# Self attention rebuilt with per-head row tiles fed through DRAM and in-loop statistics, and the second cross attention's pre-pass and loop merged into one block

## The chip, the cores and the metric

The kernel runs on one core of one Trainium2 chip. The metric is the device time of one execution in microseconds (us); every input is in DRAM at the start and the output is in DRAM at the end. Everything is float32 except a mask in bfloat16.

## What is computed

Two decoder layers on `x` of shape (64, 128, 128). Six blocks follow each other, each with a residual and a layer norm:

```
x = LN(x + self_attention_0(x))            # stage a; along the FIRST axis (64), for each of 128 positions
x = LN(x + cross_attention_0(ctx, mask))   # stage b; 16 heads of 8, 77 context rows
x = LN(x + ffn_0(x))                       # stage c; mixture of experts
x = LN(x + linear_attention(x))            # stage d
x = LN(x + cross_attention_1(ctx))         # stage e; 16 heads of 64, 77 context rows
x = LN(x + routed_block(x))                # stage f
```

Self attention of stage a, for one position and head: `q` is x times an 8-column weight and serves as key too; the logit of (t, s) is `-(|q_t|^2 + |q_s|^2 - 2 q_t.q_s) / sqrt(8)`, softmax over s, times values, then an output projection with bias. Cross attention 1, for one batch row and head: softmax of `q.k / 8` times `v`, summed through the output weight. The kernel folds v's and the output's weight of a head into one 128x128 matrix, so that "VO" of a context row is 16 x 128 numbers, and folds q's and k's weights of a head into another 128x128 matrix `g`.

## The kernel before

The residual stream lives in SBUF as `X`, 128 positions on the partitions x 64 batch rows x 128. Each stage is a block: inside it every engine runs its own program, and engines meet by counting semaphores (`done(engine, sem, n)` waits for the count of step n); between blocks all engines meet at a barrier, and a block is left only when each of its programs, SP's waits for DMAs too, has ended. The helper `Steps` (L63) writes the software pipeline: a straight prologue, a hardware loop of `unroll` steps, a straight epilogue. The order of the code inside `step` is the order on the engine.

**Stage a** (`phase_a`, L169) runs 64 steps, unrolled by 2. A step takes two positions; partition = (position of the pair, one of 64 tokens). POOL copies the tile (L254), PE turns it (L313), ACT copies it out (L268). PE projects four times with a weight that repeats the 32 columns of a head group three times (L319), and ACT makes from it, in four instructions on 32 rows each, the operands `ka` and `y` with q and q squared (L273 to L278). To keep four heads of a group apart in one contraction of 128 rows, DVE (three copies, L405) and POOL (one, L245) multiply `y` with a 0/1 mask into `qb`. PE makes the scores of the group and position in one matmul of 256 columns, 8 in a step (L331). ACT takes the exponential (L283); PE multiplies with values and a column of ones (L343, 16 matmuls of 18 columns), DVE divides (L411, L415), PE turns the result (L350), ACT copies it (L288), PE projects it (L357), DVE adds bias and residual (L422, L425) into `xa`. SP stores `xa` eight steps at a time to the DRAM tensor `sums` (L230) and loads it back in the other layout into `X` (L233). Then `row_stats` (L114) takes 64 `bn_stats` over `X`, `norm_rows` (L130) turns them into mean and reciprocal deviation, and stage b starts. SP's weight loads for stages b to d (`later`, L225) follow x in the same queue.

**Stage v** (`phase_v`, L1380) makes VO for all 4,928 context rows before stage e: 16 small matmuls for the folded weight (L1408), copies by ACT (L1427), then 39 chunks of 128 rows: four matmuls of 512 columns (L1420), two copies by ACT (L1433), two by DVE (L1443), one store to DRAM (L1401). The last chunk stores 67 rows. SP then waits for all four rings of stores (L1403), the block ends, and `norm_rows` runs for stage e. **Stage e** (`phase_e`, L1446) clears a buffer, makes `g` with 16 matmuls (L1517) and four ACT copies (L1605), and runs 64 steps, one for each batch row: PE turns x (L1550), makes keys (L1541), scores (L1528), turns the probabilities (L1561) and multiplies with VO (L1572), which SP loads for each step (L1484).

Of the code around the functions below, this matters:

```
def done(eng, sem, n, per=1):
...
    eng.wait_ge(sem, n * per + per)
...
        for n in range(-self.ahead, start):
            body(n, n % u)
        with eng.Fori(0, turns) as i:
            for k in range(u):
                body(i * u + start + k, k)
        for n in range(start + u * turns, self.count + self.behind):
            body(n, n % u)
```

## Time and profile before

| what | value |
|---|---|
| median of 3 runs | 2393.38 us (2393.01 to 2395.54) |
| the profiled execution | 2394.59 us, its span 2392.8 us |
| PE busy | 2090.4 us (87%) |
| DVE / ACT / POOL busy | 1498.9 (63%) / 1177.4 (49%) / 840.1 us (35%) |
| stage a, first to last instruction of its loop work | 6.8 to 379.2 us |
| from there to stage b's first work | to 414.4 us |
| stage v | 1441.1 to 1585.3 us |
| from there to stage e's first turned tile | to 1620.0 us |
| stage e | to 2145 us |
| kernel's instructions (all engines) | 47175 |

A span is what the profiler saw from first to last instruction; the execution's own time is 1.8 us longer. PE is the busiest engine, but an average over six stages says little on one stage, so the rows are read by stretch.

### The profile page before, as it was taken

Reading aid. Unit: us, or ns where it says so; the run is one execution under the profiler, and the core shown is the slowest. Engines: PE = TensorE matmul, PEld = TensorE weight load, DVE = VectorE, ACT = ScalarE, POOL = GpSimd, SP = SyncE. Lnnn points to the kernel's source line nnn. Section 1 sums busy time; section 2 is a strip of 40 time slices with the busy share of each in tenths; the row PEclk is TensorE's granted clock in tenths of the full one; section 3 lists DMA queues with packets and bytes.
Section 4 is the critical chain, followed back from the end, with each engine's and each line's share of the span. In section 5 each row is a group of like instructions: output and inputs, shape, how many; then the busy total and the mean of one; then the engine's idle time right before and its main releaser. Section 6 shows DMA issues by size and latency. Waiting matters only on the chain. (4 is left out here: it accounts for less than half of the span.)

```text
span 2392.8 us, 47175 instructions
## 1 busy us (share of the span) xinstructions
PE 2090.4 (87%) x15299; PEld 1443.6 (60%) x15299; DVE 1498.9 (63%) x3032; ACT 1177.4 (49%) x2251; POOL 840.1 (35%) x742
## 2 busy tenths in 40 slices
PE   6999993899998899999998999958999999972763
PEld 5777772566666444444443774427888888861542
DVE  4666665899997355544443893324666666656575
ACT  4666661688887333333333663324555555542223
POOL 1222221566665233333333440002444444434120
PEclk9999996799999899999999999978999999995776
DMA  8121121100000331111110005742322322211002
GB/s 184 18 35 18 18 35 31 43 8 7 7 8 1 99 120 71 59 48 71 71 71 36 0 1 209 302 172 60 88 85 79 88 78 86 87 51 41 1 1 71
DMA packets 140463, 152.98 MB, mean 64 GB/s; under 512 B 6620, under 2 KB 128476, under 8 KB 130780
## 3 DMA queue, kind: packets, MB, share of 16 engines
q1 hardware_dynamic: 139820, 151.54, 20.9%
q8 instruction: 36, 0.59, 0.1%
q10 hardware_dynamic: 576, 0.59, 0.1%
q14 instruction: 31, 0.25, 0.0%
HBM read 103.06 MB, written 49.05 MB: 64 GB/s over the span
## 5 line engine op out<-in xcount | busy, mean ns | idle before, releaser
L1504 POOL TENSOR_TENSOR e_pn<-e_p,e_rc 128x1232 f32<-128x1232 f32 x64 | 219.3, 3427 | 229.7 <-DVE e_rc L1678 229.7
L827 POOL TENSOR_TENSOR c_gu<-c_tb,c_sg 128x512 f32<-128x512 f32 x128 | 161.8, 1264 | 331.5 <-PE c_ps_y L872 166.2
L961 ACT ACTIVATE c_sg<-c_ps_a 128x512 f32<-128x512 f32 x160 | 95.5, 597 | 239.1 <-PE c_ps_b L857 238.9
L405 DVE TENSOR_SCALAR a_qb<-a_y,w_a_mask 128x512 f32<-128x512 f32 x192 | 137.2, 767 | 109.5 <-ACT a_y L278 109.5
L1631 ACT ACTIVATE e_pT<-e_ps_t 128x512 f32<-128x512 f32 (+1 forms) x192 | 100.0, 523 | 165.5 <-PE e_ps_t L1561 165.5
L1572 PE MATMUL e_ps_y<-e_vo,e_pT 128*128 128x128 f32 x1280 | 173.8, 275 | 2.8 <-DVE X L1683 1.8
L1675 DVE TENSOR_REDUCE e_rs<-e_p 128x16 f32<-128x1232 f32 x64 | 91.9, 1436 | 134.0 <-ACT e_p L1624 134.0
L1541 PE MATMUL e_ps_k<-cT,e_g 128*128 (+1 forms) x1024 | 171.4, 301 | 5.0 <-ACT e_kk L1618 5.0
L648 ACT ACTIVATE b_pT<-b_ps_t 77x512 f32<-77x512 f32 x256 | 144.8, 590 | 61.1 <-PE b_ps_t L580 56.4
L856 PE MATMUL c_ps_a<-c_h,w_c_w 128*128 128x512 f32 x320 | 166.8, 603 | 0.0
L857 PE MATMUL c_ps_b<-c_h,w_c_w 128*128 128x512 f32 x320 | 164.3, 595 | 0.0
L872 PE MATMUL c_ps_y<-c_gu,w_c_w 128*128 128x512 f32 x320 | 163.4, 593 | 0.5 <-POOL c_gu L827 0.5
L1572 PEld LDWEIGHTS e_ps_y<-e_vo,e_pT 128*128 128x128 f32 x1280 | 158.9, 192 | 3.6 <-issue 3.6
L245 POOL TENSOR_TENSOR a_qb<-a_y,w_a_mask 128x512 f32<-128x512 f32 x64 | 66.5, 1039 | 264.0 <-ACT a_y L278 255.7
L1528 PE MATMUL e_ps_s<-e_kk,e_xT 128*128 128x308 f32 x512 | 149.2, 433 | 8.2 <-ACT e_kk L1618 8.2
L1541 PEld LDWEIGHTS e_ps_k<-cT,e_g 128*128 128x128 f32 x1024 | 145.7, 195 | 8.7 <-ACT e_kk L1618 8.5
L580 PE MATMUL b_ps_t<-identity,b_p 128*77 128x128 f32 x1024 | 149.0, 279 | 0.8 <-ACT b_pT L648 0.7
L1035 DVE TENSOR_TENSOR c_tb<-c_ps_b,c_cb 128x512 f32<-128x512 f32 x128 | 88.1, 688 | 96.1 <-PE c_ps_b L857 95.3
L520 POOL TENSOR_TENSOR b_p<-b_p,b_rc 128x1232 f32<-128x1232 f32 x64 | 143.9, 2249 | 11.5 <-DVE b_rc L691 11.5
L1618 ACT ACTIVATE e_kk<-e_ps_k 128x462 f32<-128x462 f32 (+1 forms) x192 | 98.5, 513 | 92.5 <-PE e_ps_k L1541 92.5
L1420 PE MATMUL v_ps<-v_wvo,cT 128*128 128x512 f32 (+1 forms) x312 | 137.0, 602 | 0.7 <-ACT v_wvo L1427 0.7
L580 PEld LDWEIGHTS b_ps_t<-identity,b_p 128*77 128x77 f32 x1024 | 119.0, 150 | 29.0 <-issue 26.4
(378 smaller groups left out, 4573.6 us busy)
## 6 DMA issues: line engine op xcount, KB each, us to landing
e_vo<-vo_dram SPq DMA_DIRECT2D x64, 640.0 KB, 4.5
vo_dram<-v_vb SPq DMA_DIRECT2D x38, 1024.0 KB, 3.9
c_cb<-cb_dram SPq DMA_DIRECT2D x32, 1024.0 KB, 5.7
sums_dram<-a_xa SPq DMA_DIRECT2D x16, 256.0 KB, 3.5
X<-sums_dram SPq DMA_DIRECT2D x8, 512.0 KB, 7.6
out_dram<-X SPq DMA_DIRECT2D x8, 512.0 KB, 4.5
CTX<-ctx_dram SPq DMA_DIRECT2D x1, 2464.0 KB
b_ct<-ctxT_dram SPq DMA_DIRECT2D x32, 77.0 KB, 1.9
```

What stands on the lines that cost most here:

```text
L405: last = nc.vector.tensor_scalar(qb[:, s, :, h, :], y[:, s], st.w["a_mask"][:, h:h + 1], None, ALU.mult)
L520: nc.gpsimd.tensor_tensor(p[:, s], p[:, s], rc[:, s % 2].unsqueeze(2).to_broadcast([S, H, SC]), ALU.mult).then_inc(pn_sb, 1)
L580: last = nc.tensor.transpose(ps_t[:, j % 2, S * g:S * g + S], p[:, s, 4 * g + j, :], st.ident[:])
L648: nc.scalar.activation(pT[0:SC, s % 2, j].rearrange("p g q -> p (g q)"), ps_t[:, j % 2, :], ACT.Copy).then_inc(t_sb, 1)
L827: nc.gpsimd.tensor_tensor(gu[:, i % GR, :], tb[:, i % 2, :], sg[:, q, :], ALU.mult).then_inc(gp_sb, 1)
L856: nc.tensor.matmul(ps_a[:, bank, :], w1, rhs, start=True, stop=True)
L857: nc.tensor.matmul(ps_b[:, bank, :], w2, rhs, start=True, stop=True).then_inc(sem, 1)
L872: nc.tensor.matmul(ps_y[:, s, :], st.w["c_w2"][:, SEQ[i], :], gu[:, i % GR, :], start=i == 0, stop=i == U - 1).then_inc(y_ps, 1)
L1504: nc.gpsimd.tensor_tensor(pn[:, s % 2, 0:SC, :], p[:, s % 2].rearrange("p h k -> p k h"), rc[:, s % 2].unsqueeze(1).to_broadcast([S, SC, H ...
L1528: last = nc.tensor.matmul(ps_s[:, i, 0:4 * SC], xT[:, s, :], kk[:, s // 2, 4 * i:4 * i + 4, s % 2, :], start=True, stop=True)
L1541: last = nc.tensor.matmul(ps_k[:, (h - a) * 2 * SC:(h - a + 1) * 2 * SC], g[:, 8 * (s % 2) + h, :], pair, start=True, stop=True)
L1572: last = nc.tensor.matmul(ps_y[:, 0:D], pT[:, s % 2, j, :], vo[:, s, j, :], start=j == 0, stop=j == PC - 1)
```

## The change

Stage a. The host passes `x` already paired, once by partition (`x`) and once turned (`xT`), so POOL's copy, PE's turn and ACT's copy go. The queries of four steps (a chunk) come from one matmul of 512 columns, their squares' sums over a head's 8 columns, times -1/2, from a second. ACT copies both to SBUF, SP stores them to the DRAM tensor `qk`, and SP loads them back into `ka` and `qa` so that each head of a group has a row tile of its own at partitions 0, 32, 64 and 96: 8 rows of q, one of the half squares, one of ones. Scores are then 32 matmuls of 10 rows x 64 columns in a step, each in its own tile of the array (four row positions, two column positions). The bias is added by POOL ahead of time; DVE takes `bn_stats` of each finished step, and the statistics are transposed into `MEAN` and `RSTD` by two matmuls at the end, so `row_stats` and `norm_rows` before stage b go. The loop is unrolled by 8. The last store is split in two halves of four steps. The DRAM tensor `sums` has the position first.

Stages v and e share one block: the normalization's small operations run at its start, both sets of 16 small matmuls run at its start, the VO chunks follow, and stage e's steps follow those with no barrier. SP waits before a VO load of the straight steps only for the chunks that it reads. The four head weights arrive by one DMA into `EW`, whose space `kk` and `pT` take over.

```
     N = S // 2
-    plan = Steps(N, 2, 2, 3)
+    CH = 4
+    CT = CH * 128
...
+            chunk_in(xq, xq_in, 0)
+            chunk_in(xv, xv_in, 0)
+            chunk_in(xq, xq_in, 1)
+            sp.dma_start(xa[:, 0:FIRST, :], dram["x"][:, 0:FIRST, :]).then_inc(first_in, 16)
+            for c in range(C):
+                slot = c % 2
+                if c >= 2:
+                    sp.wait_ge(k_in[slot], KIN * (c // 2))
+                sp.wait_ge(q_sb, 8 * c + 8)
+                sp.dma_start(dram["qk"][slot, 0:D], qT[:, slot, :]).then_inc(q_st[slot], 16)
+                if c + 2 < C:
+                    sp.wait_ge(q_ps, 4 * c + 4)
+                    chunk_in(xq, xq_in, c + 2)
+                sp.wait_ge(a_sb, 4 * c + 4)
+                sp.dma_start(dram["qk"][slot, D:D + H], aT[:, slot, :]).then_inc(q_st[slot], 16)
+                if c == 0:
+                    sp.dma_start(xa[:, FIRST:N, :], dram["x"][:, FIRST:N, :]).then_inc(landed, 16)
+                sp.wait_ge(q_st[slot], 32 * (c // 2 + 1))
+                if c >= 2:
+                    sp.wait_ge(s_ps, 8 * CH * (c - 1))
+                else:
+                    sp.wait_ge(ones, 4)
+                for r in range(R):
+                    q_src = dram["qk"][slot, 32 * r:32 * r + 32].rearrange("(g d) t -> d g t", d=HD)
+                    a_src = dram["qk"][slot, D + G * r:D + G * r + G].unsqueeze(0)
+                    sp.dma_start(ka[32 * r:32 * r + HD, slot], q_src).then_inc(k_in[slot], 16)
+                    sp.dma_start(ka[32 * r + HD:32 * r + HD + 1, slot], a_src).then_inc(k_in[slot], 16)
+                    sp.dma_start(qa[32 * r:32 * r + HD, slot], q_src).then_inc(k_in[slot], 16)
+                    sp.dma_start(qa[32 * r + HD + 1:32 * r + HD + 2, slot], a_src).then_inc(k_in[slot], 16)
+                if c >= 1:
+                    if c >= 2:
+                        sp.wait_ge(v_ps, CH * (c - 1))
+                    chunk_in(xv, xv_in, c)
+                if c == 1:
+                    for dst, src in later:
+                        sp.dma_start(dst, src).then_inc(later_in, 16)
...
+            def bias(n):
...
+                nc.gpsimd.tensor_tensor(xa[:, n, :], xa[:, n, :], st.w["a_outb"][:], ALU.add).then_inc(xb_sb, 1)
...
+            def q_rows(n, s):
+                slot = s // CH
+                act.wait_ge(q_ps, n + 12)
+                if not isinstance(n, int) or n >= 0:
+                    act.wait_ge(q_st[slot], 4 * n + (32 - 16 * slot))
+                    act.wait_ge(a_ps, n + 8)
+                nc.scalar.activation(qT[:, slot, :], ps_q[:], ACT.Copy).then_inc(q_sb, 4)
+                nc.scalar.activation(sq[:], ps_q[:], ACT.Square).then_inc(q_sb, 4)
+
+            def a_rows(n, s):
+                slot = s // CH
+                act.wait_ge(a_ps, n + 11)
+                nc.scalar.activation(aT[:, slot, :], ps_q[0:H, :], ACT.Copy).then_inc(a_sb, 4)
...
+            def queries(n, s):
+                slot = s // CH
+                if not isinstance(n, int) or n >= -4:
+                    pe.wait_ge(a_sb, n + 8)
+                pe.wait_ge(xq_in[slot], 2 * n + (32 - 8 * slot))
+                nc.tensor.matmul(ps_q[:], st.w["a_wq"][:], xq[:, slot, :], start=True, stop=True).then_inc(q_ps, 4)
+
+            def squares(n, s):
+                pe.wait_ge(q_sb, 2 * n + 22)
+                nc.tensor.matmul(ps_q[0:H, :], st.w["a_half"][:], sq[:], start=True, stop=True).then_inc(a_ps, 4)
+
+            def values(n, s):
+                done(pe, v_sb, n - 1)
+                i, slot = s % CH, s // CH
+                pe.wait_ge(xv_in[slot], 2 * n + (16 - 8 * slot - 2 * i))
+                nc.tensor.matmul(ps_v[:, 0:128], xv[:, slot, 128 * i:128 * i + 128], val[:], start=True, stop=True).then_inc(v_ps, 1)
+
+            def scores(n, s):
+                i, slot = s % CH, s // CH
+                if i == 0:
+                    pe.wait_ge(k_in[slot], (KIN // 8) * n + (KIN - (KIN // 2) * slot))
+                done(pe, p_sb, n - 1)
+                done(pe, oT_sb, n - 4)
                 for g in range(G):
-                    last = nc.tensor.matmul(ps_q[:, g, :], st.w["a_wq3"][:, g, :], xT[:, s, :], start=True, stop=True)
-                last.then_inc(q_ps, 1)
-                done(pe, v_sb, n - 1)
-                nc.tensor.matmul(ps_v[:, 0:128], xT[:, s, :], val[:], start=True, stop=True).then_inc(v_ps, 1)
-
-            def scores(n, s):
-                done(pe, ka_sb, n)
-                done(pe, qb_sb, n)
-                done(pe, ql_sb, n)
-                done(pe, p_sb, n - 1)
-                for g in range(G):
-                    for j in range(2):
-                        last = nc.tensor.matmul(
-                            ps_s[64 * j:64 * j + 64, g // 2, 256 * (g % 2):256 * (g % 2) + 256],
-                            ka[:, s, g, 64 * j:64 * j + 64], qb[:, s, g, :, 64 * j:64 * j + 64],
-                            start=True, stop=True)
-                last.then_inc(s_ps, 1)
+                    for r in range(R):
+                        for j in range(2):
+                            at = slice(128 * i + 64 * j, 128 * i + 64 * j + 64)
+                            last = nc.tensor.matmul(ps_s[64 * j:64 * j + 64, r, 64 * g:64 * g + 64],
+                                                    ka[32 * r:32 * r + KR, slot, g, at], qa[32 * r:32 * r + KR, slot, g, at],
+                                                    start=True, stop=True)
+                            if g == G - 1:
+                                last.then_inc(s_ps, 1)
 
...
             def step(n, s):
                 if plan.has(n + 1):
-                    project(n + 1, 1 - s)
+                    values(n + 1, (s + 1) % 8)
+                if s % CH == 0 and plan.has(n + 8):
+                    queries(n, s)
+                if s % CH == 1 and plan.has(n + 8):
+                    squares(n, s)
                 if plan.has(n):
                     scores(n, s)
-                if plan.has(n - 2):
-                    turn_back(n - 2, s)
-                if plan.has(n + 2):
-                    turn(n + 2, s)
+                if plan.has(n - 3):
+                    turn_back(n - 3, (s - 3) % 8)
                 if plan.has(n - 1):
-                    attend(n - 1, 1 - s)
-                if plan.has(n - 2):
-                    output(n - 2, s)
+                    attend(n - 1, (s - 1) % 8)
+                if plan.has(n - 3):
+                    output(n - 3, (s - 3) % 8)
...
             def residual(n, s):
                 done(dve, out_ps, n)
-                done(dve, r_sb, n - 1)
-                nc.vector.tensor_tensor(ob[:], ps_out[:, 0:128], st.w["a_outb"][:], ALU.add).then_inc(ob_sb, 1)
-                done(dve, ob_sb, n)
-                done(dve, x_sb, n)
-                nc.vector.tensor_tensor(xa[:, n, :], ob[:], xa[:, n, :], ALU.add).then_inc(r_sb, 1)
+                done(dve, xb_sb, n)
+                nc.vector.tensor_tensor(xa[:, n, :], ps_out[:, 0:128], xa[:, n, :], ALU.add).then_inc(r_sb, 1)
+                done(dve, r_sb, n)
+                nc.vector.bn_stats(st.STATS[:, n, :], xa[:, n, :]).then_inc(st_sb, 1)
...
+        wqT, wkT, wvT, wo = (st.EW[0:DK, H * D * i:H * D * i + H * D].rearrange("p (h d) -> p h d", h=H) for i in range(4))
+        kk = st.EW[:, 0:4 * H * SC].rearrange("p (a h w k) -> p a h w k", a=2, h=H, w=2)
+        pT = st.EW[:, 4 * H * SC:4 * H * SC + 2 * PC * S].rearrange("p (a j q) -> p a j q", a=2, j=PC)
...
             for m in range(VCHUNKS):
                 sp.wait_ge(va_sb, 2 * m + 2)
                 sp.wait_ge(vd_sb, 2 * m + 2)
-                sp.dma_start(dram["vo"][H * VC * m:H * (VC * m + stored(m)), :].rearrange("(k h) e -> k (h e)", h=H), vb[0:stored(m), m % RING, :]).then_inc(gone[m % RING], 16)
-            for r in range(RING):
-                sp.wait_ge(gone[r], 16 * len(range(r, VCHUNKS, RING)))
+                sp.dma_start(dram["vo"][H * VC * m:H * (VC * m + stored(m)), :].rearrange("(k h) e -> k (h e)", h=H),
+                             vb[0:stored(m), m % RING, :]).then_inc(gone[m % RING], 16)
+
+            def rows_of(n, s):
+                upto = min((n * SC + SCP - 1) // VC + 1, VCHUNKS) if isinstance(n, int) else VCHUNKS
+                for r in range(RING):
+                    if len(range(r, upto, RING)):
+                        sp.wait_ge(gone[r], 16 * len(range(r, upto, RING)))
+                done(sp, y_ps, n - 4)
+                src = dram["vo"][bass.ds(n * SC * H, 128 * PC), :].rearrange("(c p) e -> p c e", p=128)
+                sp.dma_start(vo[:, s], src).then_inc(vo_in[s], 16)
...
-                last = nc.tensor.matmul(ps[:, 0, h // 4, D * (h % 4):D * (h % 4) + D], st.w["e_wvT"][:, h, :],
-                                        st.w["e_wo"][:, h, :], start=True, stop=True)
+                last = nc.tensor.matmul(ps[:, 4 + h // 4, D * (h % 4):D * (h % 4) + D], wvT[:, h, :],
+                                        wo[:, h, :], start=True, stop=True)
                 if h % 4 == 3:
                     last.then_inc(w_ps, 1)
+            for h in range(H):
+                last = nc.tensor.matmul(ps_s[:, h // 4, D * (h % 4):D * (h % 4) + D], wkT[:, h, :],
+                                        wqT[:, h, :], start=True, stop=True)
+                if h % 4 == 3:
+                    last.then_inc(g_ps, 1)
             pe.wait_ge(w_sb, 4)
...
+            pe.wait_ge(g_sb, 4)
...
+                    nc.tensor.matmul(ps[0:rows(m), 4 * (m % 2) + j, :], st.cT[:, VC * m:VC * m + rows(m)],
+                                     wvo[:, 512 * j:512 * j + 512], start=True, stop=True).then_inc(v_ps, 1)
+            pe.wait_ge(va_sb, 2 * VCHUNKS)
+            pe.wait_ge(vd_sb, 2 * VCHUNKS)
...
-                phase_a(nc, st, dram["x"], sums, second + later)
-                row_stats(nc, st)
-                norm_rows(nc, st, "norm_b")
+                phase_a(nc, st, dram, second + later)
                 phase_b(nc, st, dram)
...
+            st.EW = held.enter_context(nc.sbuf_tensor("EW", [128, 4 * H * D], F32))
+            last = [(st.EW[0:DK, :], dram["heads"])]
...
             phase_d(nc, st, dram)
-            phase_v(nc, st, dram)
-            norm_rows(nc, st, "norm_e")
             phase_e(nc, st, dram)
```

Three places in the order of instructions. The first is PE in stage a's hardware loop. Before, one of the two steps of a turn reads so (`a_ps_q` projection, `a_ps_v` values, `a_ps_s` scores, `a_ps_av` probabilities times values, `a_ps_oT` and `a_ps_x` turns, `a_ps_out` output):

```order
L319 MATMUL a_ps_q<-a_xT,w_a_wq 128x128 x4
L322 MATMUL a_ps_v<-a_val,a_xT 128x128
L331 MATMUL a_ps_s<-a_qb,a_ka 64x256 x8
L350 MATMUL a_ps_oT<-identity,a_o 128x128
L60 REGISTER_ALU
L313 MATMUL a_ps_x<-identity,a_x 128x128
L343 MATMUL a_ps_av<-a_vbd,a_p 64x18 x16
L357 MATMUL a_ps_out<-w_a_outw,a_oT 64x128 x4
```

Now one of the eight steps of a turn, the one that carries a chunk's second projection:

```order
L357 MATMUL a_ps_v<-a_val,a_xv 128x128
L350 REGISTER_ALU
L351 MATMUL a_ps_q<-a_sq,w_a_half 16x512
L369 MATMUL a_ps_s<-a_qa,a_ka 64x64 x32
L389 MATMUL a_ps_s<-identity,a_o 128x128
L381 MATMUL a_ps_av<-a_vbd,a_p 64x18 x16
L396 MATMUL a_ps_out<-w_a_outw,a_oT 64x128 x4
```

Four projections and one turn left every step; a projection or the squares' sum stands in two steps of four; the eight score matmuls became 32 small ones. The second place is SP, which feeds these tiles, for the third chunk (`later` loads stand just ahead of it):

```order
L253 DMA w_d_bo<-d_bo_dram 128x128
L227 DMA qk_dram<-a_qT 128x512 [waits a_q_sb,a_k_in0]
L204 DMA a_xq<-xT_dram 128x512 [waits a_q_ps]
L232 DMA qk_dram<-a_aT 16x512 [waits a_a_sb]
L243 DMA a_ka<-qk_dram 8x4x512 [waits a_s_ps,a_q_st0]
L244 DMA a_ka<-qk_dram 1x2048
L245 DMA a_qa<-qk_dram 8x4x512
L246 DMA a_qa<-qk_dram 1x2048
```

The last four stand four times for a chunk, then one load of `xv`. None of this was there before. The third place is PE at the start of the VO pass:

```order
L1405 UNCONDITIONAL_BRANCH
L1408 MATMUL v_ps<-w_e_wo,w_e_wvT 128x128 x16
L1420 MATMUL v_ps<-v_wvo,cT 128x512 x152
L1420 MATMUL v_ps<-v_wvo,cT 64x512 x4
L1385 UNCONDITIONAL_BRANCH
L1514 UNCONDITIONAL_BRANCH
L1517 MATMUL e_ps_s<-w_e_wqT,w_e_wkT 128x128 x16
L1550 MATMUL e_ps_t<-identity,e_xs 128x128 x2
```

```order
L1524 UNCONDITIONAL_BRANCH
L1527 MATMUL e_ps<-EW 128x128 x16
L1532 MATMUL e_ps<-EW 128x128 x16
L1545 MATMUL e_ps<-e_wvo,cT 128x512 x152
L1545 MATMUL e_ps<-e_wvo,cT 64x512 x4
L1577 MATMUL e_ps<-identity,e_xs 128x128 x2
```

The 16 matmuls for `g` moved ahead of the 156 large ones, and the branches between them, where the blocks met, are gone.

## Rows read from the trace of the kernel before

**Rows 1.** Busy time by stretch (window, sum, engines with counts, granted clock, DMA share, GB/s).

```profile
60.00:320.00 260.00, 252.27 (x3226) 185.63 (x3224) 176.11 (x471) 176.10 (x332) 69.69 (x95) 1.00 0.17 24
...
1500.00:1584.00 84.00, 84.00 (x197) 36.57 (x195) 33.86 (x49) 29.00 (x49) 0.00 (x0) 1.00 0.75 308
1585.00:1612.00 27.00, 0.00 (x0) 0.00 (x0) 2.48 (x11) 1.54 (x2) 0.00 (x0) 0.58 0.05 20
1620.00:1630.00 10.00, 7.76 (x26) 6.18 (x26) 0.95 (x3) 2.75 (x7) 0.87 (x3) 0.50 0.32 77
```

**Rows 2.** Timeline of PE over one step of stage a (start, busy, what, count).

```profile
196.26 1.95 PE L331 MATMUL a_ps_s<-a_qb,a_ka 128*64 128x256 f32 x16
198.14 0.33 PE L350 MATMUL a_ps_oT<-identity,a_o 128*128 128x128 f32 x1
198.51 1.11 PE L343 MATMUL a_ps_av<-a_vbd,a_p 128*64 128x18 f32 x32
199.70 0.66 PE L357 MATMUL a_ps_out<-w_a_outw,a_oT 128*64 128x128 f32 x8
200.32 1.15 PE L319 MATMUL a_ps_q<-a_xT,w_a_wq 128*128 128x128 f32 x8
201.31 0.39 PE L322 MATMUL a_ps_v<-a_val,a_xT 128*128 128x128 f32 x2
201.63 1.95 PE L331 MATMUL a_ps_s<-a_qb,a_ka 128*64 128x256 f32 x16
```

**Rows 3.** Timeline of PE: the scores of steps 2 and 62 of 0 to 63.

```profile
37.09 1.95 PE L331 MATMUL a_ps_s<-a_qb,a_ka 128*64 128x256 f32 x16
366.45 1.95 PE L331 MATMUL a_ps_s<-a_qb,a_ka 128*64 128x256 f32 x16
```

**Rows 4.** Timeline of PE in stage b: tiled matmuls and what follows each.

```profile
519.71 0.80 PE L570 MATMUL b_ps_s<-b_kbd,b_xT 32*128 32x308 f32 x8
520.44 1.10 PE L580 MATMUL b_ps_t<-identity,b_p 128*77 128x128 f32 x8
521.47 1.08 PE L589 MATMUL b_ps_o<-b_pT,b_vpad 128*32 128x128 f32 x32
```

**Rows 5.** Page, part 3: the queue that brings PE its instructions.

```profile
q8 instruction: 36, 0.59, 0.1%
```

**Rows 6.** DMA issues by tensors: count, KB each, us to landing.

```profile
vo_dram<-v_vb SPq DMA_DIRECT2D x38, 1024.0 KB, 3.9
sums_dram<-a_xa SPq DMA_DIRECT2D x16, 256.0 KB, 3.5
X<-sums_dram SPq DMA_DIRECT2D x8, 512.0 KB, 7.6
cb_dram<-c_cts SPq DMA_DIRECT2D x16, 16.0 KB, 1.4
identity<-ident_dram SPq DMA_DIRECT2D x1, 64.0 KB, 2.9
```

**Rows 7.** SP's issue of one small load, by line: ns min/median/max.

```profile
L485 SPq DMA_DIRECT2D b_ct<-ctxT_dram x32: 327/333/436, 414.8 to 713.5; - x32
```

**Rows 8.** Timeline from the end of stage a to stage b.

```profile
378.87 0.29 DVE L425 TENSOR_TENSOR a_xa<-a_ob,a_xa 128x128 f32<-128x128 f32 x1
...
392.78 3.32 DVE L126 BATCH_NORM_STATS2 STATS<-X  x14 [13.62 <-PEq L50]
414.44 1.00 POOL L503 MEMSET b_vpad<- 128x1088 f32 x1 [44.60 <-POOLq L50]
```

**Rows 9.** What SP waited for after stage v's last store.

```profile
SPq L1403 <- DMA vo_dram<-v_vb: 21.7, 1, 21.7
```

**Rows 10.** Timeline of PE: stage v's start and stage e's start.

```profile
1441.08 5.74 PE L1408 MATMUL v_ps<-w_e_wo,w_e_wvT 64*128 64x128 f32 x32 [2.08 <-PEq L50]
1619.97 0.69 PE L1550 MATMUL e_ps_t<-identity,e_xs 128*128 128x128 f32 x2 [0.69 <-ACT e_g L1605]
1634.33 3.75 PE L1528 MATMUL e_ps_s<-e_kk,e_xT 128*128 128x308 f32 x8 [0.52 <-ACT e_kk L1618]
```

406 lines of the change are left out of this document (202 added, 204 removed).

## The prediction

> **What bounds the kernel now.** I first cut the busy times into stretches. In stage a PE works 252 of 260 us at the full granted clock (1.00, 2.4 GHz), DVE and ACT 176 each [rows 1]: PE's own instructions set its step. In stage v PE is busy all 84 us. Between them PE does nothing at all for 27 us, and it starts stage e at the lower clock, 0.50 [rows 1]. So I read three things: one step of stage a piece by piece, the hand-over from a to b, and the one from v to e.
>
> A step of stage a takes (366.45 - 37.09) / 60 = 5.49 us [rows 3]. Its pieces from start to start [rows 2]: scores 1.88 (196.26 to 198.14), two turns 0.37, probabilities times values 1.19, output 0.62, projections 0.99, values 0.32; together 5.37, the rest goes to the loop's end. Counts show that a float32 matmul is two PE instructions, each with its weight load: 8 score matmuls are x16.
>
> From the last residual, 379.2, to stage b's first work, 414.4, pass 35.3 us: storing and reloading the last tiles until 392.8 less an entry, then 64 `bn_stats`, a normalization block and barriers [rows 8]. From stage v's last copy, about 1585.2, to stage e's first turn, 1619.97, pass 34.8 us [rows 10]; 21.7 of them SP waits for the last store of VO [rows 9].
>
> **The change part by part.**
>
> *Step of stage a.* The 0.99 of projections and half of the turns, 0.18, go. A chunk's two matmuls of 512 columns come: stage v's instructions take 84 / 197 = 0.43 us each [rows 1], two per matmul, so 1.7 us in four steps or 0.43 a step. Without scores the step is 5.49 - 1.88 - 0.99 - 0.18 + 0.43 = 2.87 us. The scores become 64 pairs of load and matmul of 64 columns. No row has 10 rows x 64 columns. By columns alone one takes 0.43 x 64 / 512 = 53 ns, and eight tiles that overlapped perfectly would need 64 x 53 / 8 = 0.4 us: the lower end. The upper end is no overlap: projections of 128 columns take 0.99 / 8 = 124 ns each [rows 2], half of that for 64 columns is 62 ns, or 4.0 us. The nearest rows are those that alternate tiles: probabilities times values, also 64 columns of weights, at 1.11 / 32 = 35 ns a pair [rows 2], and stage b's matmuls in four column tiles at 1.08 / 32 = 34 ns [rows 4], though alone each needs 107. There the pair itself is the limit, not its columns. I take 34 ns: 2.2 us, a step of 5.05, and -0.44 x 62 = **-27 us**.
>
> Do row tiles overlap as well? Stage b's four, of 308 columns, take (520.44 - 519.71) / 8 = 91 ns each [rows 4] against 256 alone, so yes.
>
> DVE loses three of its masked copies, POOL all masking, ACT four of six copies of q; each step gets less work than the 176 of 260 us of [rows 1], so neither takes over. The exponential of a step must end before the next scores; after scores PE still has 0.2 + 1.19 + 0.62 + 0.32 = 2.3 us of other work, and the path there (turn, ACT's copy, exponential of 1 us) is near 1.9: covered with 0.4 to spare.
>
> *The feed.* For a chunk SP issues 16 tile loads and some five other DMAs at 0.33 us [rows 7], 7 us, waits about 3.5 for stores [rows 6] and 3 for the last landing: 13.5 us, under four steps, 20.2. I cost it at nothing; if that cover went, PE would wait at every fourth step.
>
> *Start of stage a.* Before, scores run as if step 0 began at 37.09 - 2 x 5.49 = 26.1. Now the first queries come at about 14 (the same loads and folded weights, longer fills); two matmuls of 512 columns at the low clock (1.7 each), ACT's copies (1.8) and a store (3.5) bring 23, SP's issues 28. But 3.7 MB of x are issued ahead in the same queue, at about 20; at the 308 GB/s of [rows 1] they need 12 us, and the tiles land near 35. The first step at the low clock costs another 4 to 5: as if step 0 began at 40. **+14 us**, between +5 (no queueing) and +24. The 5.6 MB of weights for later stages then stand ahead of the third chunk: 18 us from 45 on, store, issues and landing 12 more, so 77, where the chunk is needed at 80. Hidden, barely.
>
> *Loop turns.* The queue for PE's instructions moved 36 packets of 16 KB [rows 5]. The program's order has some 8,950 PE instructions (64 bytes each, 0.57 MB), so every packet was fetched once and no loop was fetched again; the longest body has 548. The new body has about 1,756, or 110 KB, and jumps back five times. If each jump waits for one fetch, it costs from 1.4 (a DMA of 16 KB) to 2.9 us (64 KB) [rows 6]: 0 to 15 in all. I take **+7 us**.
>
> *From a to b.* Statistics leave the path: they stand in the loop, where DVE has room, and the final small operations, near 7 us, lie beside the DMAs. What stays is issue and landing of a half-size store, 0.9 + 3.5, its way back, between 2.9 (64 KB) and 7.6 (512 KB) [rows 6], taken as 3.8 since it moves whole rows of 32 KB, and 1.7 to leave and enter a block (392.8 less the last landing at 391.1). 9.9 instead of 35.3: **-25 us**; bounds -28 and -21.
>
> *From v to e.* Barriers, normalization, `g` and the wait for the store all stood between [rows 9, 10]; 1.3 us remain: -33.5. Stage e's start, 14.4 us from 1619.97 to 1634.33, and its first scores of 3.75 ran at 0.50 [rows 1, 10]; at full clock 8 and 2.3: -8 (bounds 0, -9). The 16 matmuls for `g` now delay stage v: 5.7 us at the low clock [rows 10], 2.9 at the full: +4. The first VO load queues behind the slow last store, 21.7 + 4.5; stage e needs it 24 us after stage v: +2 (0 to 8). Together **-35.5 us**.
>
> **Sum:** -27 + 14 + 7 - 25 - 35.5 = -66.5 against the profiled execution's 2394.6 (span 2392.8), which is 1.2 above the median of the runs: about **2327 us** as a median.
>
> **The rivals.**
>
> 1. *No overlap of the small matmuls* (the slower side). Place: the scores. For it: no row has so few rows and columns at once. Against it: [rows 2, 4]. Price: 4.0 instead of 2.2 us, +111, so 2438. It decides from 2.2 + 66.5 / 62 = 3.3 us a step, 51 ns a pair.
>
> 2. *Pairs go faster than 34 ns.* Weight loads here go to four row positions; stage b's row tiles overlap 256 / 91 = 2.8-fold, which would give 64 x 53 / 2.8 = 1.2 us. At 1.7, midway to 2.2, the time is 31 us less, 2296. The Trainium skill (TensorE: Matmul & The Clock Gate, "Wait — 56ns, not 53.3ns?") puts the least spacing of matmuls near 25 ns however few their columns; 64 of them would be 1.6 us, and the time 2290.
>
> 3. *Every block of the loop's code is waited for.* Seven blocks, five times, at 1.4 to 2.9 us: 49 to 102, about 68 more than my 7: 2395. Against it: a body of 548 ran without refetching [rows 5], and seven blocks could arrive while 40 us of steps run. The Trainium skill (Runtime: NRT & Kernel Launch, "Instruction fetch mechanics") says that PE's instruction memory is a queue of 16 KiB blocks, 128 KiB long, and that a jump out of its window must wait for a fetch; by it the new body would just miss fitting and each jump would stall. No row here has a body that long.
>
> 4. *The feed is late.* If the 16 loads, to 8 or fewer partitions, land one after another at 1.4 us [rows 6], a chunk needs 22 + 3.5, 26 us; the step becomes 6.5 and the time 2417. Against it: loads of stage v's size flow at 308 GB/s.
>
> 5. *The clock falls.* PE's granted clock is 1.00 where it is busy 97% and 0.50 at 78% [rows 1]. If tiny matmuls do not hold it, a step that is nearly all PE goes from 5.05 towards 9 us: + 3.9 x 62, some 2570.
>
> **How the numbers follow.** Forecast 0.55, rivals 0.20 (2), 0.09 (1), 0.06 (3), 0.06 (4), 0.04 (5). The forecast's own bounds (start +10, jumps +8, third chunk +10, hand-overs +10; fewer on the other side) reach 2300 to 2360. With rival 2 and most of 3 the range is 2285 to 2385; 1, 4 and 5, 0.19, stay out. The measurement tells 0.2%, some 5 us, from no change. Slower is 1, 4, 5 less their mildest forms: 0.15; same 0.03; faster 0.82.
>
> **What would show it.** Right: scores' piece near 2.2 us and a step near 5.0; first scores near 35; no wait for the tile loads at later chunks; near 10 us from the last residual to stage b; stage e's first turn within 2 us of stage v's last copy at clock 1.00; about 52 instruction packets if no loop is fetched again, 35 more if each turn is. Wrong: a score piece over 3.3 us, a clock under 1.00 in the loop, or waits on DMA every fourth step.

## The result, and the profile of the changed kernel

The changed kernel takes **2488.08 us** (median of 4 runs, 2484.77 to 2496.05) against 2393.2 before: ratio 1.040, 95% interval 1.037 to 1.043, so 95 us slower. The prediction said 2327, and 2385 at most. Rival 5 (the clock falls) came true, and a part of rival 3 (code is waited for), beside a cost that no case named, a wait of 1.2 us in every step, and 14 us of waits for the second and third chunk, where the forecast's bounds had 10 for the third.

Stage a first: windows of core 0 (window, sum, busy PE, PEld, DVE, ACT, POOL with counts, recorded clock, DMA share, GB/s).

```profile
100.00:150.00 50.00, 41.90 (x753) 29.52 (x753) 11.05 (x46) 11.81 (x20) 3.17 (x7) 0.64 0.28 53
...
300.00:350.00 50.00, 39.23 (x719) 29.56 (x713) 11.75 (x49) 10.09 (x18) 3.17 (x7) 0.50 0.23 42
```

Before, PE was busy 252 of 260 us at clock 1.00 [rows 1]. Now it is busy 39 to 42 of 50 at 0.64 and 0.50. The timeline of PE over one step and the next one's scores:

```profile
202.86 0.95 PE L369 MATMUL a_ps_s<-a_qa,a_ka 10*64 10x64 f32 x64
203.74 0.33 PE L389 MATMUL a_ps_s<-identity,a_o 128*128 128x128 f32 x1
204.00 1.11 PE L381 MATMUL a_ps_av<-a_vbd,a_p 128*64 128x18 f32 x32
206.29 1.07 PE L396 MATMUL a_ps_out<-w_a_outw,a_oT 128*64 128x128 f32 x8 [1.18 <-DVE a_xa L457]
207.29 0.80 PE L357 MATMUL a_ps_v<-a_val,a_xv 128*128 128x128 f32 x2
208.02 1.28 PE L369 MATMUL a_ps_s<-a_qa,a_ka 10*64 10x64 f32 x64
209.23 0.47 PE L389 MATMUL a_ps_s<-identity,a_o 128*128 128x128 f32 x1
```

Two things are to be seen. The durations give the speed of PE: probabilities times values (L381) takes 1.11 us at the full clock (as in [rows 2]) and 1.90 at the half, 1.2 GHz; it is 1.90 or more in 57 of 64 steps, and this step is one of the 7. And PE stands 1.18 us before the output projection. The step that begins here at 208.02 ends at 214.49: 6.47 us. PE's waits between 30 and 540 us (what waited, on whom: us in total, times, longest):

```profile
PE a_ps_out L396 <- DVE a_xa L457: 68.6, 59, 1.2
PE a_ps_v L357 <- DMA a_xv<-xT_dram: 13.9, 2, 8.9
PE a_ps_v L357 <- issue: 13.6, 5, 2.8
...
PE a_ps_s L369 <- issue: 11.7, 6, 3.2
```

The output of tile n-3 overwrites the bank of the output of n-4, so it waits for DVE's residual (L457) of n-4. DVE's timeline in that step shows why that is late:

```profile
205.23 0.59 DVE L440 COPY a_vbd<-a_ps_v 64x128 f32<-64x128 f32 x2 [5.13 <-PE a_ps_av L381]
205.85 0.29 DVE L457 TENSOR_TENSOR a_xa<-a_ps_out,a_xa 128x128 f32 x1
```

DVE had been idle for 5.13 us. In its program the copy of the values stands ahead of the residual, and that copy waits until PE has ended L381. The residual, ready since the step before, is queued behind it.

The loop's jump, a timeline of PE, and the page's row of instruction fetches:

```profile
160.25 0.79 PE L357 MATMUL a_ps_v<-a_val,a_xv 128*128 128x128 f32 x2 [2.76 <-issue]
160.83 1.91 PE L347 MATMUL a_ps_q<-a_xq,w_a_wq 128*128 128x512 f32 x2
162.68 0.51 PE L369 MATMUL a_ps_s<-a_qa,a_ka 10*64 10x64 f32 x15
165.48 1.07 PE L369 MATMUL a_ps_s<-a_qa,a_ka 10*64 10x64 f32 x49 [2.30 <-issue]
```
```profile
q8 instruction: 98, 1.61, 0.3%
```

Each of the five jumps brings two or so such pauses, together 25.3 us (13.6 + 11.7), and the queue moved 98 packets, 46 more than the 52 that the prediction gave a program in which no loop is fetched again.

The start and the end of stage a (PE's first scores; then the last residual and the first work of stage b):

```profile
40.19 1.28 PE L369 MATMUL a_ps_s<-a_qa,a_ka 10*64 10x64 f32 x64 [11.91 <-DMA a_qa<-qk_dram]
```
```profile
527.30 0.29 DVE L457 TENSOR_TENSOR a_xa<-a_ps_out,a_xa 128x128 f32<-128x128 f32 x1 [1.27 <-PE a_ps_out L396]
...
539.93 0.36 SPq L542 DMA_DIRECT2D b_ct<-ctxT_dram  x1
```

From the last residual to stage b pass 12.6 us (35.3 before). At the other hand-over stage e's first turn follows stage v's last matmul after 1.12 us, and its first scores run at the full clock, 2.36 us against 3.75 in [rows 10]:

```profile
1715.44 0.50 PE L1577 MATMUL e_ps<-identity,e_xs 128*128 128x128 f32 x2 [1.12 <-DVE e_xs L1724]
...
1725.09 2.36 PE L1555 MATMUL e_ps<-EW,e_xT 128*128 128x308 f32 x8 [0.52 <-ACT EW L1654]
```

**The ledger.** Start: 40.2 instead of 26.1, +14. From the first scores to the last, 515.85, 475.7 us for 63 steps where before 63 x 5.49 = 345.9: +130, of which 25 are pauses for code, 14 waits for the values' columns of the second and third chunk, and 91 the steps themselves, 6.93 on average. From the last scores to the last residual: 11.5 us where it was about 7, +4.5. To stage b: -23. Stages v and e: -31.5, by the first run below. The sum, +94, is the 95 measured.

### The profile page after: what moved, and what is told of

Its sections match the earlier page's. It is cut to its first block and busy times, and to the rows that moved or that the text cites. A ratio compares the mean times of both kernels' runs of the same rounds, so it can differ in the third digit from the quotient of the medians.

```text
span 2484.5 us, 51315 instructions
## 1 busy us (share of the span) xinstructions
PE 2125.8 (86%) x17863; PEld 1462.0 (59%) x17863; DVE 1354.8 (55%) x2781; ACT 1041.9 (42%) x1975; POOL 779.4 (31%) x682
## 5 line engine op out<-in xcount | busy, mean ns | idle before, releaser
L440 DVE COPY a_vbd<-a_ps_v 64x128 f32<-64x128 f32 x128 | 37.0, 289 | 386.7 <-PE a_ps_av L381 372.6
L1599 PE MATMUL e_ps<-e_vo,EW 128*128 128x128 f32 x1280 | 173.8, 275 | 2.8 <-DVE X L1747 1.8
L1568 PE MATMUL e_ps<-cT,e_g 128*128 (+1 forms) x1024 | 166.8, 296 | 5.2 <-ACT EW L1654 5.2
L1667 ACT ACTIVATE EW<-e_ps 128x512 f32<-128x512 f32 (+1 forms) x192 | 99.9, 522 | 166.9 <-PE e_ps L1588 166.9
L1599 PEld LDWEIGHTS e_ps<-e_vo,EW 128*128 128x128 f32 x1280 | 158.9, 192 | 3.6 <-issue 3.6
L279 POOL TENSOR_TENSOR a_xa<-a_xa,w_a_outb 128x128 f32 (+1 forms) x64 | 28.6, 454 | 411.2 <-ACT a_p L313 408.8
L1555 PE MATMUL e_ps<-EW,e_xT 128*128 128x308 f32 x512 | 149.3, 433 | 8.3 <-ACT EW L1654 8.3
L1568 PEld LDWEIGHTS e_ps<-cT,e_g 128*128 128x128 f32 x1024 | 141.9, 191 | 8.1 <-ACT EW L1654 7.9
L1545 PE MATMUL e_ps<-e_wvo,cT 128*128 128x512 f32 (+1 forms) x312 | 136.2, 599 | 0.9 <-DVE e_g L1708 0.9
L1654 ACT ACTIVATE EW<-e_ps 128x462 f32<-128x462 f32 (+1 forms) x192 | 98.7, 514 | 86.5 <-PE e_ps L1568 86.5
```

The source lines that it names most:

```text
L1545: nc.tensor.matmul(ps[0:rows(m), 4 * (m % 2) + j, :], st.cT[:, VC * m:VC * m + rows(m)], wvo[:, 512 * j:512 * j + 512], start=True, stop=T ...
L1555: last = nc.tensor.matmul(ps_s[:, i, 0:4 * SC], xT[:, s, :], kk[:, s // 2, 4 * i:4 * i + 4, s % 2, :], start=True, stop=True)
L1568: last = nc.tensor.matmul(ps_k[:, (h - a) * 2 * SC:(h - a + 1) * 2 * SC], g[:, 8 * (s % 2) + h, :], pair, start=True, stop=True)
L1599: last = nc.tensor.matmul(ps_y[:, 0:D], pT[:, s % 2, j, :], vo[:, s, j, :], start=j == 0, stop=j == PC - 1)
```

## Experiments

Each ratio is to the kernel before, measured beside it. "Full" is the number of steps, in the one execution that was profiled, in which L381 took about 1.11 us rather than 1.90, of those whose records stand in one row of the timeline (32 of them, 64 in the run with this piece twice).

| run | median us | ratio (95%) | full |
|---|---|---|---|
| the changed kernel | 2488.1 | 1.040 (1.037 to 1.043) | 7 of 64 |
| v and e alone | 2363.2 | 0.987 (0.985 to 0.989) | all |
| residual first | 2412.5 | 1.007 (1.004 to 1.009) | 1 of 59 |
| filled wait | 2487.3 | 1.040 (1.037 to 1.043) | 19 of 63 |
| residual first, written out | 2388.3 | 0.998 (0.997 to 0.999) | 4 of 61 |
| 512 columns added, loop | 2373.1 | 0.991 (0.990 to 0.993) | 49 of 62 |
| the same, 128 rows by 64 columns | 2377.7 | 0.994 (0.992 to 0.996) | 44 of 61 |
| the same, 10 rows by 64 columns | 2516.2 | 1.051 (1.050 to 1.053) | 0 of 60 |
| the same, 10 rows by 128 columns | 2524.6 | 1.054 (1.052 to 1.056) | 0 of 55 |
| probabilities times values twice | 2488.8 | 1.040 (1.038 to 1.042) | 12 of 57 |
| 512 columns added, residual not first | 2504.7 | 1.046 (1.044 to 1.048) | 46 of 58 |
| 512 columns, written out | 2351.5 | 0.982 (0.981 to 0.984) | 46 of 63 |
| 256 columns, written out | 2355.2 | 0.982 (0.979 to 0.985) | 38 of 62 |
| and weights behind chunk 4 | 2353.9 | 0.983 (0.980 to 0.985) | 51 of 63 |
| and weights in four parts | 2354.6 | 0.982 (0.980 to 0.985) | 43 of 63 |
| and two added matmuls at the end | **2341.8** | 0.977 (0.975 to 0.979) | 53 of 63 |

**1. Stages v and e alone.** The functions of the change from `phase_e` on, with the kernel before's `phase_a`, `row_stats` and normalization. Against the changed kernel:

```
-                phase_a(nc, st, dram, second + later)
+                phase_a(nc, st, dram["x"], dram["sums"], second + later)
+                row_stats(nc, st)
+                norm_rows(nc, st, "norm_b")
```

> The block of stages v and e alone, on the kernel before (stage a, its row statistics and its normalization block as before). Theory (stages v and e gave what the prediction said, and the loss is all in stage a): 35 us faster than before, 2358, and stage e's first turn at clock 1.00. Rival (the longer program, or the earlier VO loads, cost something in stages v and e): less than 20 us faster, 2373 or more. The difference to the changed kernel, 130 us by the theory, is then the price of the new stage a.

31.5 us faster. So the hand-over from v to e paid nearly what was forecast, and stage a with what follows costs 126.

**2. The residual first**, in DVE's step of stage a:

```
+                if plan.has(n - 4):
+                    residual(n - 4, (s - 4) % 8)
                 if plan.has(n + 1):
                     values(n + 1, (s + 1) % 8)
-                if plan.has(n - 4):
-                    residual(n - 4, (s - 4) % 8)
```

> The changed kernel with one edit: in DVE's step of stage a the residual add and its statistics stand ahead of the copies of the values. Theory 1 (PE's wait of 1.2 us a step for the residual is what leaves PE idle and lets the clock fall): the wait for the residual goes, the clock is 1.00 in the loop, a step is near 4.1 us plus some 5 us at each of five jumps, and stage a is 150 to 180 us shorter than in the changed kernel: 2310 to 2340. Theory 2 (the small matmuls do not hold the clock, whatever the wait): only 1.2 us a step go, 65 us in all, the clock stays at 0.50 to 0.60: about 2422. Theory 3 (DVE is late for another reason): no change, 2488.

Theory 2's number: 76 us less than the changed kernel, and the clock did not come back. PE's timeline and a window of that kernel:

```profile
119.55 1.29 PE L369 MATMUL a_ps_s<-a_qa,a_ka 10*64 10x64 f32 x64
120.77 0.47 PE L389 MATMUL a_ps_s<-identity,a_o 128*128 128x128 f32 x1
121.17 1.90 PE L381 MATMUL a_ps_av<-a_vbd,a_p 128*64 128x18 f32 x32
122.90 1.10 PE L396 MATMUL a_ps_out<-w_a_outw,a_oT 128*64 128x128 f32 x8
```
```profile
110.00:120.00 10.00, 10.00 (x222) 8.21 (x214) 3.36 (x14) 2.50 (x5) 0.90 (x2) 1.00 0.04 10
```

The wait is gone (a plain step is 5.1 us) and PE is busy 10.00 of 10 us, yet L381 takes 1.90. The window's recorded clock, 1.00, does not fit that: the same instructions take 1.11 us at 1.00 in [rows 1, 2]. From here on I read the speed from durations.

**3. The wait filled** with a matmul that nobody reads, in two of four steps:

```
+                if s % CH >= 2 and plan.has(n) and plan.has(n + 8):
+                    pe.wait_ge(a_sb, n + 12 - s % CH)
+                    nc.tensor.matmul(ps_q[:, 0:384], st.ident[:], st.ident[:].unsqueeze(1).to_broadcast([128, 3, 128]),
+                                     start=True, stop=True)
```

> The changed kernel, its order of DVE kept, with one more matmul of 384 columns into an unused bank behind probabilities times values in every step with the number 2 or 3 of 4, in the time in which PE waits for the residual; its result is not used. It adds 0.64 us of work at the full clock, 1.3 at the half. Theory 1 (idle time lets the clock fall): the clock rises above 0.6 in the loop and the kernel becomes faster although it works more, 2380 to 2450. Theory 2 (small matmuls do not hold the clock): the clock stays at 0.50 to 0.55, and the time is 2488 to 2500.

No change in time, but 19 steps at full speed instead of 7, behind the added matmuls. Neither number fits either theory well. The wait was filled in part only: PE still stood for the residual 33 times, 38.0 us in all, where it was 59 times and 68.6 us.

**4. Steps written out.** `Steps(N, 8, 4, 56, unroll=8)`: steps 8 to 55 one after another, no jump, on top of the residual first.

> The kernel with the residual first, and stage a's steps 8 to 55 written out one after another in place of a loop of 8 steps that jumps back five times. Theory (each jump waits for code: 4.5 to 6 us in two pieces): 20 to 28 us less than the kernel with the residual first, no step that is longer than its neighbours by a wait of issue, packets of PE's instructions near 120 as now or fewer. Rival (code that is fetched in line comes too slowly for 64 small matmuls a step, and PE waits for it in every step): no gain, or a loss of 20 us and more.

24 us less than with the loop, as the theory said: the price of the jumps. The page's row of instruction fetches and a window of it:

```profile
q8 instruction: 87, 1.43, 0.3%
```
```profile
200.00:210.00 10.00, 10.00 (x219) 8.31 (x214) 3.37 (x14) 2.38 (x4) 0.91 (x2) 0.50 0.27 67
```

No idle time, no jump, and half speed from 111 us on in all but a few steps. So idle time is not the only cause. What is left is what PE executes, and the next runs test that. The packets also price the refetching: this program writes out 32 steps more than the loop does, some 27 packets by 1,756 instructions of 64 bytes in eight steps (an estimate), so the changed kernel would need about 60 if nothing were fetched twice, and its 98 are 38 more, near the 35 of a body fetched again at each of five jumps.

**5. A wide matmul in every step.** With the residual first, in the loop:

```
+            def fill(n, s):
...
+                nc.tensor.matmul(ps_q[:, 0:512], st.ident[:],
+                                 st.ident[:].unsqueeze(1).to_broadcast([128, 4, 128]), start=True, stop=True)
+
             def step(n, s):
+                if plan.has(n):
+                    fill(n, s)
```

> The kernel with the residual first, and at the head of each of the 64 steps of stage a one more matmul of 512 columns against the identity into the bank of the queries, whose result nobody reads: 0.86 us of work at the full clock, 1.8 at the half. In the runs so far PE worked 10.00 of 10 us at half speed with the residual first, so idle time can not be the reason alone; the rare steps at full speed stood behind matmuls of 512 columns. Theory 1 (what holds the clock is wide matmuls, which the 64 small ones replaced): the pieces of a step run at full speed (probabilities times values 1.11 us, not 1.90), a turn of 8 steps takes 43 us instead of 51, and the kernel is 50 to 70 us faster than the one with the residual first, 2345 to 2365. Theory 2 (the low clock has to do with the short matmuls themselves, present or not beside wide ones): the pieces stay at half speed and the kernel is 64 x 1.8 us slower, 2525.

PE has more to do, and the kernel is 39 us faster. Its timeline, one step:

```profile
255.95 0.91 PE L369 MATMUL a_ps_s<-a_qa,a_ka 10*64 10x64 f32 x64
256.80 0.33 PE L389 MATMUL a_ps_s<-identity,a_o 128*128 128x128 f32 x1
257.05 1.11 PE L381 MATMUL a_ps_av<-a_vbd,a_p 128*64 128x18 f32 x32
258.01 0.64 PE L396 MATMUL a_ps_out<-w_a_outw,a_oT 128*64 128x128 f32 x8
258.57 1.13 PE L407 MATMUL a_ps_q<-identity 128*128 128x512 f32 x2
259.54 0.38 PE L357 MATMUL a_ps_v<-a_val,a_xv 128*128 128x128 f32 x2
259.85 0.91 PE L369 MATMUL a_ps_s<-a_qa,a_ka 10*64 10x64 f32 x64
```

3.90 us with the added matmul against 5.1 without. The slow steps that remain begin behind jumps and waits; the last seven begin behind a pause of 0.96 us and never got faster again.

**6. Which part of the array.** The added matmul of run 5 again, with smaller weights: `ps_q[0:64, 0:512]` from `st.ident[0:10, 0:64]`; from `st.ident[:, 0:64]`; and all of `ps_q` from `st.ident[0:10, :]`.

> The kernel with the residual first and an added matmul of 512 columns a step in the loop, but that matmul uses 10 rows and 64 columns of the array, the size of a score's, where the run before it used 128 by 128. PE's time in it is the same. Theory A (the length of the streams holds the clock, whatever part of the array they use): full speed in about as many steps as there, 2365 to 2385. Theory B (the part of the array at work counts): half speed, 2412 plus 64 x 1.8, 2500 to 2525.

> The added matmul of 512 columns a step in the loop, residual first, with 128 rows and 64 columns of the array. With 128 by 128 it gave full speed in 49 of 62 steps and 2373; with 10 rows by 64 columns half speed in all and 2516. If the rows in use decide: full speed in most steps, 2370 to 2385. If the product of rows and columns decides, half of the array may hold it in fewer steps: 2390 to 2450. If the columns decide: near 2516.

> The same with 10 rows and 128 columns of the array. If the rows decide (or the product, here a thirteenth of the array): half speed, 2505 to 2520. If the columns decide: full speed, 2370 to 2385.

Timelines of PE, of the run with 10 rows by 128 columns, then of the one with 128 rows by 64:

```profile
247.53 1.90 PE L381 MATMUL a_ps_av<-a_vbd,a_p 128*64 128x18 f32 x32
249.26 1.10 PE L396 MATMUL a_ps_out<-w_a_outw,a_oT 128*64 128x128 f32 x8
250.29 2.07 PE L407 MATMUL a_ps_q<-identity 10*128 10x512 f32 x2
```
```profile
254.10 1.11 PE L381 MATMUL a_ps_av<-a_vbd,a_p 128*64 128x18 f32 x32
255.06 0.64 PE L396 MATMUL a_ps_out<-w_a_outw,a_oT 128*64 128x128 f32 x8
255.52 1.02 PE L407 MATMUL a_ps_q<-identity 128*64 128x512 f32 x2
```

With 10 rows no step is at full speed, whether 64 or 128 columns are in use; with 128 rows 64 columns do nearly as well as 128. So the columns alone do not decide. The rows do, or the product of rows and columns: 128 by 64, half the product, held nearly as many steps, and 10 by 128, a thirteenth of it, none. With 10 rows the product is always small, so these four shapes don't separate the two. The scores use 10 rows.

**7. The control: as much time in small matmuls**, `for h in [*range(H), *range(H)]:` in the loop of L381, with the residual first.

> The control to the added wide matmul: the kernel with the residual first, and probabilities times values issued twice in each step (32 more small matmuls of 18 columns, the same results again): about the same time of PE as the wide one, 1.8 us at half speed. Theory 1 (wide matmuls hold the clock, and not PE's being busy): it stays at half speed, a step is 1.75 us longer, 2412 + 64 x 1.75 = 2524, and some 10 us more for code. Rival (any further work of that length would hold the clock): 2370 to 2390.

76 us slower than with the residual first alone, most steps at half speed, but 12 of 57 at full, so less slow than forecast. These matmuls use 128 rows and stream 18 columns each: some effect, far from that of one matmul of 512. So full rows alone are not enough either.

**8. Is the wait a cause too?** The wide matmul in the changed kernel, DVE's order kept.

> The changed kernel, DVE's order kept (so with the wait of 1.18 us for the residual), and the added matmul of 512 columns by 128 by 128 a step. Theory (the clock and the wait are two costs, each of its own): full speed in most steps, the wait stays at 1.2 us a step; against the same with the residual first (2373) 64 x 1.1 = 70 us more, 2440, and 45 us less than the changed kernel. Rival 1 (the wait is what makes the clock fall, after all): half speed, 2488 plus 64 x 1.8, about 2600. Rival 2 (at full speed the added matmul delays the output enough that DVE is in time): near 2380.

All three missed: 2505, slower than the changed kernel. PE's timeline:

```profile
267.03 0.66 PE L396 MATMUL a_ps_out<-w_a_outw,a_oT 128*64 128x128 f32 x8 [1.18 <-DVE a_xa L469]
...
270.96 1.11 PE L381 MATMUL a_ps_av<-a_vbd,a_p 128*64 128x18 f32 x32
273.25 1.12 PE L396 MATMUL a_ps_out<-w_a_outw,a_oT 128*64 128x128 f32 x8 [1.18 <-DVE a_xa L469]
274.31 2.07 PE L407 MATMUL a_ps_q<-identity 128*128 128x512 f32 x2
276.17 0.45 PE L357 MATMUL a_ps_v<-a_val,a_xv 128*128 128x128 f32 x2
276.55 0.91 PE L369 MATMUL a_ps_s<-a_qa,a_ka 10*64 10x64 f32 x64
```

Behind most pauses of 1.18 us the output takes 1.12 us instead of 0.64 and the wide matmul 2.07 instead of 1.13; then PE is fast again until the next pause. (L381 alone would call these steps full.) Behind 14 of the 59, as in the first row, the output kept full speed, at 0.66. So the wait costs itself and, in about three steps of four, some 1.4 us of speed behind it, and the gains of the two cures do not add up: against 2488, the edit of DVE's order gives -76, the wide matmul alone +17, both -115.

**9. Towards the better kernel.** All with the residual first: the wide matmul with the steps written out; half as wide; then the loads moved in SP's program; then two wide matmuls in the last 8 steps.

> The same added matmul in the kernel whose steps 8 to 55 are written out. Theory 1: full speed, a step of 4.4 us and 4.8 with its share of queries and squares, 60 to 80 us faster than the same without the added matmuls: 2310 to 2330. Theory 2: 115 us slower, 2500.

> As the kernel before it, with 256 columns in place of 512 in each step. Asks how much is needed: if the full clock holds, 25 us less than with 512 (0.43 us a step); if it holds in a part of the steps only, between that and 2390; by theory 2, 2440.

2351 and 2355, not 2320: pauses for code (11.9 us in 7 in the first, 18.9 in 12 in the second) and for DMAs still come, and many are followed by slow steps; from a pause near 330 us on, the last 11 steps (12 in the second) never got faster again. 256 columns hold fewer steps and cost less each: even.

```
-                if c == 0:
-                    sp.dma_start(xa[:, FIRST:N, :], dram["x"][:, FIRST:N, :]).then_inc(landed, 16)
...
+                if c == 0:
+                    sp.dma_start(xa[:, FIRST:N, :], dram["x"][:, FIRST:N, :]).then_inc(landed, 16)
...
-                if c == 1:
+                if c == 4:
                     for dst, src in later:
```

> As the kernel with 512 columns written out, and in SP's queue of stage a the bulk of x is loaded behind the first chunk's tile loads and not ahead of them, and the weights for later stages behind the fifth chunk's and not the second's. Theory (the waits of 11.8, 5.2 and 13.2 us at the start of stage a are for DMAs that stand behind these 9 MB): the first scores come 3 to 8 us earlier, the third chunk's wait of 13 us goes, together 15 to 20 us less than the same without the edit, 2295 to 2310. Rival (the time is in the issues and landings of the 16 tile loads themselves): less than 5 us.

> As the kernel with 512 columns and the steps written out, with the bulk of x behind the first chunk's tile loads, and the weights for later stages in four parts behind the tile loads of chunks 2 to 5. In the run with all of them behind chunk 4, the wait of 13.6 us only moved there (PE idle from 137 to 151 us, again for the values' columns). Theory (one part is small enough for the slack of a chunk's feed): that wait goes, 12 to 18 us less than that run, 2335 to 2342. Rival (the loads of values' columns wait for something else): unchanged, 2354.

Neither gained. The wait for the values' columns, from 79.3 to 94.1 us with the weights behind chunk 1, moved with the weights to chunk 4. Timelines of PE: the run with 512 columns written out; the run with the weights behind chunk 4; the run with the weights in four parts:

```profile
57.41 0.77 PE L358 MATMUL a_ps_v<-a_val,a_xv 128*128 128x128 f32 x2 [4.68 <-DMA a_xv<-xT_dram]
...
94.06 0.77 PE L358 MATMUL a_ps_v<-a_val,a_xv 128*128 128x128 f32 x2 [14.78 <-DMA a_xv<-xT_dram]
```
```profile
150.54 0.77 PE L358 MATMUL a_ps_v<-a_val,a_xv 128*128 128x128 f32 x2 [13.63 <-DMA a_xv<-xT_dram]
```
```profile
58.38 0.77 PE L359 MATMUL a_ps_v<-a_val,a_xv 128*128 128x128 f32 x2 [12.19 <-DMA a_xv<-xT_dram]
```

That the weights cause this wait is shown: in four parts they leave three short ones, 5.6 us together. The bulk of x is the other half. Put behind the first chunk's tile loads, it lets the first scores' wait fall from 13.6 to 7 us, but it then stands ahead of the second chunk's values' columns, whose wait near 57 us grows from 4.7 to 12.2 (11.5 in the run before). What the first chunk gained, the second lost. In the profiled executions PE's waits on DMAs fell from 34.3 us to 25.2 in all with the four parts, but the medians are the same: pauses for code came to 14.3 us against 11.9, and 43 steps were full against 46.

> As the kernel with the weights in four parts, and in the last 8 steps, which have no queries and squares, two added matmuls of 512 columns. In the run with one, the last 14 steps stayed at half speed from a pause at 331 us on. Theory (one wide matmul a step holds the full clock but does not bring it back, two do): the last 8 steps run at 1.11 us for probabilities times values, and cost 8 x 5.3 instead of 8 x 6.8: 10 us less than the kernel without the second one. Rival: they stay at half speed and cost 8 x 1.8 = 14 us more.

13 us less, a little more than said. (The last run's executions lie between 2335 and 2345 us, those of the run before it between 2348 and 2364; the run with 512 columns written out reached from 2335 to 2364, so the lead over that one is less sure.) PE's timeline near the end, two steps apart in the first and last row:

```profile
337.02 1.11 PE L383 MATMUL a_ps_av<-a_vbd,a_p 128*64 128x18 f32 x32
337.98 0.64 PE L398 MATMUL a_ps_out<-w_a_outw,a_oT 128*64 128x128 f32 x8
338.55 1.98 PE L409 MATMUL a_ps_q<-identity 128*128 128x512 f32 x4
...
346.54 1.11 PE L383 MATMUL a_ps_av<-a_vbd,a_p 128*64 128x18 f32 x32
```

These steps take 4.76 us; with one wide matmul they took 6.8. At 2341.8 us this kernel beats both, by 2.3% and 6%, with work that nobody reads.

## Why the prediction was wrong

- **The price of the scores: wrong in size, on the good side.** Forecast 34 ns a pair, 2.2 us. Measured 0.88 us (202.86 to 203.74), 14 ns, at the full clock and 1.21, 19 ns, at the half. Rival 2 was right on this and even too high at 1.7. The nearest rows, stage b's four column tiles, did not carry over to four row positions times two column positions. The Trainium skill (TensorE: Matmul & The Clock Gate, "Wait — 56ns, not 53.3ns?") puts the least spacing of matmuls near 25 ns; these tiled ones start every 14 ns, so here the measurement decides.
- **The clock: the step that failed.** I gave rival 5 a chance of 0.04 and wrote "if tiny matmuls do not hold it". They don't. The sign "a clock under 1.00 in the loop" came, at 0.50 to 0.64. The forecast step of 5.05 us was added up from rows at the full clock; it measured 6.93 without the pauses. Four steps at half speed with no wait take 24.0 us, 6.0 each (run 2, four steps from 102.41 us on). At full speed a plain step is 3.90 less 0.97 of added work, and two of four carry 0.97 for queries or squares: 3.4 us (an estimate from run 5). So the half speed costs some 2.6 us a step, by that estimate, and the wait 1.2; without both, the cheap scores would have made the step shorter than forecast. I had asked only whether PE would be busy, having read [rows 1] as a matter of the busy share. Run 4 shows PE busy all the time at half speed, and runs 5 to 7 that an added matmul of 512 columns over 128 rows brings most steps back to full speed, one over 10 rows none, and 32 more small ones of 18 columns 12 of 57. The old scores streamed 256 columns over 128 rows 16 times a step, and the old projections 128 columns 8 times [rows 2]; the change took both out. That their going is the cause is inferred from the added matmuls; no run put them back one by one. The Trainium skill (TensorE: Matmul & The Clock Gate, "Part 1: The HAM clock gate (the "warmup" mystery)") says that the gate goes by how busy PE has been. With busy as the profile counts it, rows of PE busy 10.00 of 10 us at half speed disagree with that as a sufficient condition.
- **No wait on DVE: wrong by an omission.** I compared DVE's busy time only and called the exponential's path covered. What took over was not a busy engine but an idle one, waiting in program order: DVE's residual behind a copy that waits for PE. It cost 76 us in this kernel.
- **Loop turns: mechanism right, size wrong.** +7 forecast, 24 to 25 measured: there are two or so pauses of 2 to 3 us at each jump, not one. Rival 3 was right that the body is fetched again at every jump (38 to 46 packets more), but PE waits about twice at a jump (11 pauses in all), not for each of the seven blocks, so its 49 to 102 was too much. The Trainium skill (Runtime: NRT & Kernel Launch, "Instruction fetch mechanics") holds that a jump out of the window of fetched code must wait; the extra packets and the pauses agree. The prediction's "by it the new body would just miss fitting" does not follow: 110 KB is less than the 128 KiB that it names. That the body did not stay is shown by the packets alone.
- **The start: right in size, partly by luck.** "As if step 0 began at 40" was tiles at 35 and 5 for a slow first step. The first scores came at 40.2, so the tiles were 5 later than said, and the slow steps went on for the whole stage and are counted there.
- **The feed:** nothing after the third chunk, as forecast, so rival 4 is out. The third chunk was "hidden, barely" and was not: 8.9 us, and 5.0 for the second. The third waits for the 5.6 MB ahead of its values' columns in the queue (run 9).
- **From a to b: right in mechanism**, -23 against -25: the way from store to stage b took 12.6 us, not 9.9.
- **From v to e: right in mechanism**, -31.5 against -35.5. The signs came as given: first turn within 2 us, scores of 2.4 us at the full clock.
- **The rival of small overlap (1):** its sign, a score piece over 3.3 us, did not come.

What stays open: how much of the mixture of rows, stream length and idle time makes the clock fall was not mapped; the runs separate only the shapes named, and neither the rows from the product of rows and columns, nor the loss of the old scores from that of the old projections. The added matmuls multiplied an identity, mostly zeros; whether other numbers would do the same was not tried. Whether a useful computation of 128 rows could take the place of the added matmul was not tried. How many of the slow steps follow a pause of code and how many one of data was not separated either.

## What to carry to other kernels

Cutting matmuls into few-row tiles can save PE's time on paper and lose its clock: look at what is left in the step that streams many columns over all rows, and read the speed from the durations of an instruction that has not changed. When an engine's step is reordered, ask for every instruction in it what stands ahead and what that one waits for; busy shares don't show it. A loop body that outgrew its old size pays at every jump, and an experiment with the steps written out prices that in one run.
